# A mixture-of-experts kernel: experts of ranks 12 to 15 share their token tiles with ranks 24 to 27

## The chip, the cores and the metric

One core of one Trainium2 chip. The time is device time in microseconds (us) of one execution of the whole kernel. The kernel before was timed in three runs: 305.01, 306.79 and 306.94 us, median 306.79 us.

## What is computed

1024 tokens of 512 features go through two layers. The first is a grouped convolution with a conditioning term, followed by a gated feed-forward net of octonion ternary weights. The second mixes channels with a small conditioned net and then runs a mixture of experts. Only this last part is touched by the change; cut to what matters, and in float32:

```
logits = xf @ gate_w.T                        # (1024, 32 experts)
w, idx = top_k(logits, 2); w = softmax(w)
combine = zeros((1024, 32)).at[arange, idx].add(w)
for each expert (W, b, c):                    # W is 512 x 512, c is a column of combine
    out += c[:, None] * (xf @ W.T + b)
```

So each token needs two experts: 2048 token-expert products of 512 x 512, on average 64 per expert, of very uneven number.

## The kernel before, in words

The first layer (up to some 175 us) is not touched: TensorE multiplies the hidden layer (`hidden`, L1165, and `down`, L1346), and beside it each group of 128 tokens gets its logits, its two experts and its place in an expert's queue.

**Ranks and places.** After the first 512 tokens the 32 experts are ranked by how many of these tokens chose them (`rank_experts`, `order_experts`). From then on an expert is known by its rank; rank 0 is the fullest. A table `TILES` (L93) says statically which ranks stand in which tile. A tile is 128 gathered tokens (128 partitions), and an entry `(p0, w, rank, pos)` says: `w` tokens from partition `p0` belong to `rank`, beginning at its place `pos`. In the kernel before there are 23 tiles:

- tiles 0 to 3 and 4 to 7: ranks 0 to 7, two ranks of 64 places side by side, twice (called pairs here),
- tile 8: places 128 to 159 of ranks 0 to 3, four groups of 32 (quads),
- tiles 9 to 16: ranks 8 to 15, one rank of 128 places each (full tiles),
- tiles 17 to 20: ranks 16 to 23, two ranks of 64 places each (pairs),
- tiles 21 and 22: ranks 24 to 31, four ranks of 32 places each (quads).

Tokens for which the table has no place would be computed in a loop behind the static tiles (`todo`, `pe.Fori`), two tiles at a time.

**What one tile takes.** GpSimd gathers its rows from `y_tab` (`gather_tile`, L519); TensorE transposes the four 128 x 128 blocks (`transposes`, L1283); VectorE copies them to `xT` (`xt_evac`, L902); TensorE multiplies (`product`, L1298 to L1312); ScalarE evacuates and weighs (`evac`, L694); GpSimd scatters the rows to `r_tab` (`scatter`, L527). `product(t)` loops over the four 128-row chunks of the contraction, and inside a chunk over the groups of the tile:

```
for c in range(c0, c1):
    for p0, w, r, _ in TILES[t]:
        v = mm(RS[t % 2][p0:p0 + w], xT[t % 2][:, c, p0:p0 + w], wbuf[buffer(r)][:, c], ...)
```

The stationary operand is the tokens of the group (128 rows by `w` columns), the moving one the expert's weights, 512 columns. A group of `w` tokens thus uses `w` of the 128 columns of TensorE's array, from column `p0` on. TensorE's order in this stage is written out by hand: transposes of tile t + 1, then the product of tile t (L1374 to L1422).

**Weights.** An expert's weights are 1 MB (128 partitions x 2048 float32). There are 16 buffers; rank r below 16 uses buffer r, and the others reuse them by the table `SECOND`. SyncE issues the loads in `load_w` (L420), in the order of the ranks; ranks 12 to 31 are loaded in one run (L465). A load into a buffer in its second use first waits until the product of the last tile that reads its first content is done (`released`, `r_mm`, L426). What stands behind such a wait on SyncE is issued only afterwards. `load_recs` (L429) loads the records (token number, row of the result, weight) for each run of tiles of one form, listed in `RECS`.

Behind the last tile, SyncE waits for the scatters, loads `parts` from `r_tab` (L489), VectorE adds them to `acc` (L1046, L1047) and ScalarE's queue writes `out`.

Of the kernel before, what the change touches and what calls it, by code (L numbers as in the profile page):

```python
# [31 lines left out]

F32 = mybir.dt.float32
F32R = mybir.dt.float32r
# [3 lines left out]
ALU = mybir.AluOpType  # L38
# [3 lines left out]
P = 128  # L42
NB, CH, D = 32, 32, 512
TOK = NB * CH
# [13 lines left out]
E = 32  # L58
DC = D // P
U = 8  # L60
NW = 2 * U
EARLY, MIDDLE, SOON = 3, 9, 12
# [5 lines left out]

CHUNKS = TOK // P
XMAX = 32  # L70
assert 2 * TOK // P + E // 2 <= XMAX
PADROW = 1 << 20

NA, QUAD, PAIR = 16, P // 4, P // 2
SPLIT, NQ, FULL, PAIRS, QUADS = 8, 4, 8, 4, 2
FIRST = SPLIT // 2
AT_EXTRA = FIRST + SPLIT // 2
AT_FULL = AT_EXTRA + 1  # L80
FIRST_B = AT_FULL + FULL
AT_QUADS = FIRST_B + PAIRS
TS = AT_QUADS + QUADS
assert SPLIT + FULL == NA and NA + 2 * PAIRS + 4 * QUADS == E and NA <= NW


def pairs(rank, pos):
    return [[(PAIR * q, PAIR, rank + i + PAIRS * q, pos) for q in range(2)] for i in range(PAIRS)]
# [4 lines left out]
TILES = (pairs(0, 0) + pairs(0, PAIR)  # L93
         + [[(QUAD * q, QUAD, q, P) for q in range(NQ)]]
         + [[(0, P, SPLIT + i, 0)] for i in range(FULL)]
         + pairs(NA, 0)
         + [[(QUAD * q, QUAD, NA + 2 * PAIRS + i + QUADS * q, 0) for q in range(4)] for i in range(QUADS)])
assert len(TILES) == TS
RECS = (FIRST, AT_EXTRA, AT_FULL, FIRST_B, AT_QUADS, TS)
SECOND = (4, 5, 6, 7, 0, 1, 2, 3) + tuple(range(8, NA))  # L100


def buffer(rank):

    return rank if rank < NA else SECOND[rank - NA]


def released(b):

    return max(t for t in range(FIRST_B) if any(g[2] == b for g in TILES[t])) + 1  # L110


C_ID = 0
# [30 lines left out]
def build_adaln_ffn(nc, a):  # L144
    ctx = ExitStack()
    with ctx:
# [105 lines left out]
        cnt, incl, excl = (counts[:, i:i + 1] for i in range(3))  # L252
# [27 lines left out]
        rank_c, is_a, cap, gap_c = (cols[:, i:i + 1] for i in range(4))  # L280
# [37 lines left out]
        def sem(name):  # L318
            return ctx.enter_context(nc.semaphore(name))
# [29 lines left out]
            sem(s) for s in ("cnt_mm", "more_done", "incl_mm", "before_done", "list_mm", "todo_done"))  # L349
        recs_in = [sem(f"recs_in{g}") for g in range(len(RECS))]  # L350
        hist_mm, rank_done, order_mm, order_done, offset_done = (sem(s) for s in ("hist_mm", "rank_done", "order_mm", "order_done", "offset_done"))
# [28 lines left out]
        def recs_group(t):  # L380

            g = next(i for i, end in enumerate(RECS) if t < end)
            return recs_in[g], 16 * len(TILES[t])
# [19 lines left out]
        def _(sp):  # L403
# [16 lines left out]
            def load_w(r):  # L420

                b = buffer(r)
                e = sp.value_load(order[0:1, r:r + 1], min_val=0, max_val=E - 1)
                if r >= NA:
                    sp.wait_ge(w_in[b], 16)
                    sp.wait_ge(r_mm, released(b))  # L426
                sp.dma_start(wbuf[b][:], a["w"][bass.ds(e, 1)].rearrange("a p c d -> p (a c) d")).then_inc(w_in[b], 16)

            def load_recs(g):  # L429

                t0, t1 = RECS[g - 1] if g else 0, RECS[g]
                for p0, w, r, pos in TILES[t0]:
                    sp.dma_start(recs[p0:p0 + w, t0:t1], slots_v[pos:pos + w, r:r + t1 - t0]).then_inc(recs_in[g], 16)
# [28 lines left out]
            sp.wait_ge(recs_out, 2 * NT * 16)  # L462
            for g in range(1, len(RECS)):
                load_recs(g)
            for r in range(SOON, E):  # L465
                load_w(r)


            def load_further(r, c, u):
# [4 lines left out]
            with sp.If(bodies > 0):  # L474
                with sp.Fori(1, bodies + 1) as g:
                    for u in range(XU):
                        e = sp.value_load(todo[0:1, bass.ds(g * XU + (u - XU), 1)], min_val=0, max_val=E - 1)
                        c = sp.value_load(todo[0:1, bass.ds(g * XU + (u + XMAX - XU), 1)], min_val=0, max_val=CHUNKS)
                        r = sp.value_load(todo[0:1, bass.ds(g * XU + (u + 2 * XMAX - XU), 1)], min_val=0, max_val=E - 1)
# [238 lines left out]
        def _(dve):  # L718
            chain = [0]

            def link(*results):

                for ins in results:
                    chain[0] += 1
                    ins.then_inc(dve_chain, 1)
                dve.wait_ge(dve_chain, chain[0])
# [178 lines left out]
            for half in range(2):  # L905
                for c in range(HC):
                    n = half * HC + c
# [85 lines left out]
            link(nc.vector.tensor_scalar(cap, rank_c, float(SPLIT), -1.0, ALU.is_lt, ALU.mult))  # L993
            link(nc.vector.scalar_tensor_tensor(cnt, gap_c, cap, cnt, ALU.mult, ALU.add))

            link(nc.vector.tensor_scalar(is_a, rank_c, float(NA), None, ALU.is_lt))
            link(nc.vector.tensor_scalar(cap, rank_c, float(NQ), float(QUAD), ALU.is_lt, ALU.mult))
            link(nc.vector.scalar_tensor_tensor(cap, is_a, float(P - PAIR), cap, ALU.mult, ALU.add))
            link(nc.vector.tensor_scalar(excl, rank_c, float(NA + 2 * PAIRS), float(PAIR - QUAD), ALU.is_lt, ALU.mult))
            link(nc.vector.tensor_tensor(cap, cap, excl, ALU.add))  # L1000
            link(nc.vector.tensor_scalar(cap, cap, float(QUAD), None, ALU.add))

            link(nc.vector.tensor_scalar(junk[0:E, 0:8], cf[0:E, C_THR:C_THR + 8], cnt, 0.0, ALU.is_lt, ALU.add, accum_out=more[:]))
# [46 lines left out]
        def _(pe):  # L1050
# [247 lines left out]
            def product(t, c0, c1):  # L1298

                if c0 == 0:  # L1300
                    pe.wait_ge(xt_done, t + 1)
                    if t >= 2:
                        pe.wait_ge(res_done, t - 1)
                    if t < 2:
                        pe.wait_ge(h_done, 2 * HC)
                    for _, _, r, _ in TILES[t]:
                        pe.wait_ge(w_in[buffer(r)], 16 if r < NA else 32)
                for c in range(c0, c1):
                    for p0, w, r, _ in TILES[t]:
                        v = mm(RS[t % 2][p0:p0 + w], xT[t % 2][:, c, p0:p0 + w], wbuf[buffer(r)][:, c], start=(c == 0), stop=(c == DC - 1))  # L1310
                if c1 == DC:
                    v.then_inc(r_mm, 1)  # L1312
# [242 lines left out]
```

## Time and profile before

| | us |
|---|---|
| median of 3 runs | 306.79 |
| the profiled execution, its own time | 306.5 |
| its span, first to last instruction | 304.6 |
| TensorE (PE) busy | 271.9 |
| VectorE (DVE) busy | 129.6 |
| ScalarE (ACT) busy | 77.1 |
| GpSimd (POOL) busy | 74.8 |

The profile is of one execution. The 1.9 us between its time and its span lie around the first and the last instruction. "Busy" of TensorE counts every microsecond in which some matmul is in flight, however much of the array it uses. PEld are its weight loads (the stationary operand), which run beside matmuls. A float32 matmul of the program appears as two records. Idle time of an engine that is not the bottleneck costs nothing.

### The profile page before, as it was taken

To read this page: it belongs to the slowest core of one execution; us is meant where nothing else is said; L and a number is where in the kernel's file an instruction comes from. 1 tells how busy PE (TensorE), PEld (TensorE's weight loads), DVE (VectorE), ACT (ScalarE), POOL (GpSimd) and SP (SyncE) were. 2 spreads that over 40 slices of the span, in tenths; PEclk is the share of its full clock that TensorE was granted. 3 is DMA by queue.
4 is the path that set the end of the run, shared out by engine and by line. 5 is a ranking of instruction groups with operands and counts; after the bars stand their busy time and mean duration, and the time that the engine had idled before them with its cause. 6 is when DMAs were issued, how large, how long until landed. Compare 5 with 4: busy or idle time off the path is not lost.

```text
span 304.6 us, 4189 instructions
## 1 busy us (share of the span) xinstructions
PE 271.9 (89%) x1468; PEld 164.7 (54%) x1468; DVE 129.6 (43%) x375; ACT 77.1 (25%) x138; POOL 74.8 (25%) x75
## 2 busy tenths in 40 slices
PE   7968999999999999999999999969999999999000
PEld 3335677688777778788877744323344454333000
DVE  1366757766713334665404454044432111010085
ACT  1263755334111134333211122100111111111000
POOL 0440700000000000037051233374444555422100
PEclk9999999999999999999999999979999999999855
DMA  7990000000000100082199729379999999840398
GB/s 264 390 320 0 1 2 0 3 0 2 0 34 34 37 36 0 2 315 100 12 343 407 295 48 346 125 252 392 411 389 421 415 418 398 329 182 35 127 398 346
DMA packets 17269, 58.10 MB, mean 191 GB/s; under 512 B 4272, under 2 KB 5968, under 8 KB 12896
## 3 DMA queue, kind: packets, MB, share of 16 engines
q1 hardware_dynamic: 11616, 46.84, 39.9%
q0 software_dynamic: 4192, 8.43, 7.8%
q10 hardware_dynamic: 1440, 2.56, 2.2%
q8 instruction: 12, 0.20, 0.3%
q14 instruction: 9, 0.07, 0.1%
HBM read 51.23 MB, written 10.85 MB: 204 GB/s over the span
## 4 chain that ended last, share of the span: by engine, by line
PE 78%; DMA 10%; DVE 4%; issue 3%; ACT 2%; SPq 1%; POOL 1%; ACTq 0%; POOLq 0%; DVEq 0%
PE bank L1165 26%; PE bank L1310 22%; PE bank L1346 13%; DMA parts<-r_tab 4%; PE bank L1283 3%; PE bank L1059 3%; PE bank L1220 2%; PE bank L1241 2%; DMA cf<-in_cf 2%; DMA slots<-kept,sid 1%; DMA yg<-y_tab,recs 1%; PE bank L1227 1%; SPq L489 1%; PE bank L1069 1%; POOL slots L512 1%
## 5 line engine op out<-in xcount | busy, mean ns | idle before, releaser
L1310 PE MATMUL bank<-wbuf,xT 128*64 128x512 f32 (+2 forms) x352 | 85.4, 604 | 0.0
L1310 PEld LDWEIGHTS bank<-wbuf,xT 128*64 128x64 f32 (+2 forms) x352 | 27.1, 141 | 40.0 <-issue 39.7
L512 POOL DMA_INDIRECT slots<-kept,sid x16 | 15.9, 991 | 123.6 <-DVE sid L869 120.5
L902 DVE COPY xT<-bank 128x512 f32<-128x512 f32 x23 | 15.9, 691 | 55.7 <-PE bank L1283 55.7
L1346 PE MATMUL bank<-md,hhi 128*128 128x512 f32 x88 | 38.4, 437 | 0.0
L694 ACT ACTIVATE res<-bank,recs 128x512 f32<-128x512 f32 x23 | 15.8, 687 | 82.2 <-PE bank L1310 82.2
L1165 PE MATMUL bank<-y0hi,mg 128*128 128x512 f32 x88 | 35.2, 411 | 1.4 <-ACT y0hi L576 1.4
L1346 PE MATMUL bank<-md,hlo 128*128 128x512 f32 x88 | 34.5, 392 | 0.0
L1165 PE MATMUL bank<-y0hi,mu 128*128 128x512 f32 x88 | 33.7, 396 | 0.7 <-DVE mu L767 0.7
L1165 PE MATMUL bank<-y0lo,mg 128*128 128x512 f32 x88 | 33.7, 394 | 0.2 <-DVE y0lo L763 0.2
L527 POOL DMA_INDIRECT r_tab<-res,recs x23 | 23.3, 1012 | 42.3 <-ACT res L694 41.1
L1165 PE MATMUL bank<-y0lo,mu 128*128 128x512 f32 x88 | 33.6, 393 | 0.0
L824 DVE TENSOR_TENSOR htmp<-bank,stmp 128x512 f32<-128x512 f32 x22 | 15.2, 691 | 31.3 <-PE bank L1165 20.6
L519 POOL DMA_INDIRECT yg<-y_tab,recs x23 | 23.5, 1020 | 19.0 <-DMA recs<-slots 12.6
L1283 PEld LDWEIGHTS bank<-cf,yg 128*128 128x128 f32 x92 | 10.7, 144 | 18.0 <-issue 16.2
L622 ACT ACTIVATE hhi<-htmp 128x512 fp32r<-128x512 f32 x22 | 13.9, 630 | 23.4 <-DVE htmp L824 23.4
L1165 PEld LDWEIGHTS bank<-y0hi,mg 128*128 128x128 f32 x88 | 16.5, 188 | 6.0 <-issue 2.7
L618 ACT ACTIVATE stmp<-bank,small 128x512 f32<-128x512 f32 x22 | 15.2, 690 | 16.4 <-PE bank L1165 16.3
L1165 PEld LDWEIGHTS bank<-y0hi,mu 128*128 128x128 f32 x88 | 16.5, 188 | 4.7 <-ACT mu L594 1.1
L1346 PEld LDWEIGHTS bank<-md,hhi 128*128 128x128 f32 x88 | 16.6, 188 | 4.2 <-issue 1.4
L1346 PEld LDWEIGHTS bank<-md,hlo 128*128 128x128 f32 x88 | 16.6, 189 | 4.1 <-issue 1.4
L1165 PEld LDWEIGHTS bank<-y0lo,mg 128*128 128x128 f32 x88 | 16.4, 188 | 3.9 <-DVE y0lo L763 0.6
(183 smaller groups left out, 286.5 us busy)
## 6 DMA issues: line engine op xcount, KB each, us to landing
wbuf<-in_w SPq DMA_DIRECT2D x32, 1024.0 KB, 11.5
parts<-r_tab SPq DMA_DIRECT2D x8, 512.0 KB, 6.5
acc<-in_x SPq DMA_DIRECT2D x1, 2048.0 KB, 15.3
y_tab<-yv SPq DMA_DIRECT2D x8, 256.0 KB, 2.2
out<-acc ACTq DMA_DIRECT2D x8, 256.0 KB, 5.8
base<-in_base SPq DMA_DIRECT2D x3, 352.0 KB, 7.6
xp_first<-in_xp SPq DMA_DIRECT2D x1, 1040.0 KB, 7.5
xp_second<-in_xp SPq DMA_DIRECT2D x1, 1040.0 KB, 9.6
```

The lines of the kernel that those rows point to most:

```text
L512: pool.indirect_dma_start(out=slots, out_offset=bass.IndirectOffsetOnAxis(ap=sid[:, j, k:k + 1], axis=0), in_=rec[:, j, k], in_offset=None ...
L519: pool.indirect_dma_start(out=yg[b][:], out_offset=None, in_=y_tab[0:HALF] if first else y_tab, in_offset=bass.IndirectOffsetOnAxis(ap=rec ...
L527: pool.indirect_dma_start(out=r_tab, out_offset=bass.IndirectOffsetOnAxis(ap=recs[:, slot, 1:2].bitcast(U32), axis=0), in_=res[b][:], in_o ...
L618: nc.scalar.activation(stmp[:, n % 2], G[n % 2][:], ACT.Silu, scale=wsc[:, 0:1]).then_inc(silu_done, 1)
L622: nc.scalar.activation(hhi[:, n % HC], htmp[:, n % 2], ACT.Copy).then_inc(hhi_done, 1)
L694: nc.scalar.activation(res[b][:], bank_[:], ACT.Copy, scale=recs[:, slot, 2:3].bitcast(F32)).then_inc(res_done, 1)
L824: nc.vector.tensor_tensor(htmp[:, n % 2], UU[n % 2][:], stmp[:, n % 2], ALU.mult).then_inc(h_done, 1)
L902: nc.vector.tensor_copy(xT[half_][:].rearrange("p c t -> p (c t)"), bank_[:]).then_inc(xt_done, 1)
L1165: v = mm(bank_[:], tab[:, r, n % HC], (y0hi, y0lo)[part][:, r, HALF * half:HALF * (half + 1)], start=(r == 0 and part == 0), stop=(r == R ...
L1283: v = nc.tensor.transpose(bank_[:, P * c:P * (c + 1)], yg[b][:, P * c:P * (c + 1)], ident)
L1310: v = mm(RS[t % 2][p0:p0 + w], xT[t % 2][:, c, p0:p0 + w], wbuf[buffer(r)][:, c], start=(c == 0), stop=(c == DC - 1))
L1346: v = mm(DN[j % 2][:], h[:, c, P * t:P * (t + 1)], md[:, c], start=(c == 0 and part == 0), stop=(c == HC - 1 and part == 1))
```

## The change

Ranks 12 to 15 get 96 places instead of 128. Their tiles (13 to 16) have three groups: 64 and 32 places of rank 12 + i, and in the last 32 partitions the 32 places of rank 24 + i. Ranks 24 to 27 need no quads tile any more, so that one quads tile (ranks 28 to 31) is left, and 22 tiles in all: the forms are 8 pairs, 1 quads, 4 full, 4 of three groups, 4 pairs, 1 quads. The weights from rank 12 on are loaded in the order in which the tiles use them (12, 24, 13, 25, 14, 26, 15, 27, 16, 20, 17, 21, ...), and `SECOND` gives second uses of buffers in that order. VectorE computes the new capacities with two instructions more. `most_chunks` and its assert run on the host while the kernel is built and put nothing on the chip.

```
+SPLIT, NQ, FULL, MOST, PAIRS, QUADS = 8, 4, 4, 4, 4, 1
-SPLIT, NQ, FULL, PAIRS, QUADS = 8, 4, 8, 4, 2
...
          + [[(0, P, SPLIT + i, 0)] for i in range(FULL)]
+         + [[(0, PAIR, NF + i, 0), (PAIR, QUAD, NF + i, PAIR), (P - QUAD, QUAD, NA + 2 * PAIRS + i, 0)] for i in range(MOST)]
          + pairs(NA, 0)
-         + [[(QUAD * q, QUAD, NA + 2 * PAIRS + i + QUADS * q, 0) for q in range(4)] for i in range(QUADS)])
+         + [[(QUAD * q, QUAD, NA + 2 * PAIRS + MOST + i + QUADS * q, 0) for q in range(4)] for i in range(QUADS)])
-RECS = (FIRST, AT_EXTRA, AT_FULL, FIRST_B, AT_QUADS, TS)
-SECOND = (4, 5, 6, 7, 0, 1, 2, 3) + tuple(range(8, NA))
+RECS = (FIRST, AT_EXTRA, AT_FULL, AT_MOST, FIRST_B, AT_QUADS, TS)
+USED = list(dict.fromkeys(r for tile in TILES for _, _, r, _ in tile))
+SECOND = dict(zip((r for r in USED if r >= NA), (4, 5, 6, 7, 0, 1, 2, 3) + tuple(range(8, NA))))
...
-            for r in range(SOON, E):
-                load_w(r)
+            for r in USED:
+                if r >= SOON:
+                    load_w(r)
...
-            link(nc.vector.tensor_scalar(is_a, rank_c, float(NA), None, ALU.is_lt))
+            link(nc.vector.tensor_scalar(is_a, rank_c, float(NF), None, ALU.is_lt))
             link(nc.vector.tensor_scalar(cap, rank_c, float(NQ), float(QUAD), ALU.is_lt, ALU.mult))
-            link(nc.vector.scalar_tensor_tensor(cap, is_a, float(P - PAIR), cap, ALU.mult, ALU.add))
-            link(nc.vector.tensor_scalar(excl, rank_c, float(NA + 2 * PAIRS), float(PAIR - QUAD), ALU.is_lt, ALU.mult))
-            link(nc.vector.tensor_tensor(cap, cap, excl, ALU.add))
+            link(nc.vector.scalar_tensor_tensor(cap, is_a, float(QUAD), cap, ALU.mult, ALU.add))
+            for below_ in (NA, NA + 2 * PAIRS):
+                link(nc.vector.tensor_scalar(excl, rank_c, float(below_), float(QUAD), ALU.is_lt, ALU.mult))
+                link(nc.vector.tensor_tensor(cap, cap, excl, ALU.add))
```

On TensorE, at tiles 12 and 13, this stands in the kernel before (L1283 are transposes, L1310 products; wbuf12 holds the weights of rank 12, bank0 to bank3 are PSUM banks; the last column is partitions x elements of the result):

```order
L1310 MATMUL bank3<-wbuf10_113,xT1_97 128x512 x4
L1283 MATMUL bank1<-cf_125,yg5_120 128x128 x4
L1310 MATMUL bank2<-wbuf11_114,xT0_96 128x512 x4
L1283 MATMUL bank0<-cf_125,yg6_121 128x128 x4
L1310 MATMUL bank3<-wbuf12_115,xT1_97 128x512 x4
L1283 MATMUL bank1<-cf_125,yg7_122 128x128 x4
```

and this in the changed one, whose lines are numbered 22 higher there (wbuf4 now holds rank 24):

```order
L1305 MATMUL bank0<-cf_125,yg6_121 128x128 x4
L1332 MATMUL bank3<-wbuf12_115,xT1_97 64x512
L1332 MATMUL bank3<-wbuf12_115,xT1_97 32x512
L1332 MATMUL bank3<-wbuf4_87,xT1_97 32x512
L1332 MATMUL bank3<-wbuf12_115,xT1_97 64x512
L1332 MATMUL bank3<-wbuf12_115,xT1_97 32x512
L1332 MATMUL bank3<-wbuf4_87,xT1_97 32x512
```

Four matmuls of 128 tokens became four times three, of 64, 32 and 32 tokens in turn; the same holds for tiles 14 to 16.

On SyncE, the loads behind the records, before (wbuf4 takes rank 16; ISA and TENSOR_LOAD rows read the expert's number and wait):

```order
L427 DMA wbuf12_115<-in_w 128x2048
L423 TENSOR_LOAD order_142
L423 ISA x2
L427 ISA
L427 DMA wbuf13_116<-in_w 128x2048
L423 TENSOR_LOAD order_142
L423 ISA x2
L427 ISA
L427 DMA wbuf14_117<-in_w 128x2048
```

and in the changed kernel, 20 lines higher (wbuf4 takes rank 24):

```order
L447 DMA wbuf12_115<-in_w 128x2048
L443 TENSOR_LOAD order_142
L443 ISA x2
L447 ISA
L447 DMA wbuf4_87<-in_w 128x2048
L443 TENSOR_LOAD order_142
L443 ISA x2
L447 ISA
L447 DMA wbuf13_116<-in_w 128x2048
L443 TENSOR_LOAD order_142
```

The load into wbuf4, which waits for the product of tile 4, now stands ahead of those into buffers 13, 14 and 15, which wait for nothing.

## Rows read from the trace of the kernel before

**Rows 1.** The page: span, busy time, clock and DMA slices, chain by engine.

```profile
span 304.6 us, 4189 instructions
...
PE 271.9 (89%) x1468; PEld 164.7 (54%) x1468; DVE 129.6 (43%) x375; ACT 77.1 (25%) x138; POOL 74.8 (25%) x75
...
PEclk9999999999999999999999999979999999999855
DMA  7990000000000100082199729379999999840398
...
PE 78%; DMA 10%; DVE 4%; issue 3%; ACT 2%; SPq 1%; POOL 1%; ACTq 0%; POOLq 0%; DVEq 0%
```

**Rows 2.** Busy time by stretch, 210 to 282 us.

```profile
210.00:230.00 20.00, 20.00 (x124) 7.64 (x121) 9.31 (x40) 2.75 (x4) 9.63 (x10) 1.00 1.00 402
230.00:258.00 28.00, 28.00 (x90) 13.85 (x88) 4.84 (x7) 5.01 (x8) 14.34 (x15) 1.00 1.02 413
258.00:275.00 17.00, 17.00 (x86) 6.07 (x88) 2.92 (x5) 3.21 (x5) 5.06 (x5) 1.00 0.64 252
```

Columns: stretch and its length; busy time (and instructions) of PE, PEld, DVE, ACT, POOL; granted clock of TensorE; DMA share; GB/s.

**Rows 3.** The chain that ended last, pieces in order of time.

```profile
254.25 3.44 PE bank L1310 x8
257.68 0.44 PE bank L1283 x4
258.12 3.58 PE bank L1310 x16
...
270.63 3.58 PE bank L1310 x16
274.21 0.59 PE bank L1283 x4
274.80 7.05 PE bank L1310 x64
```

Columns: start, length (us), what, records.

**Rows 4.** Weight loads in time: a pair tile, a quads tile, a full tile.

```profile
220.25 0.14 PEld L1310 LDWEIGHTS bank<-wbuf,xT 128*64 128x64 f32 x2 [0.29 <-issue]
220.68 0.14 PEld L1310 LDWEIGHTS bank<-wbuf,xT 128*64 128x64 f32 x2 [0.29 <-issue]
...
223.68 0.13 PEld L1310 LDWEIGHTS bank<-wbuf,xT 128*32 128x32 f32 x4 [0.30 <-issue]
224.11 0.13 PEld L1310 LDWEIGHTS bank<-wbuf,xT 128*32 128x32 f32 x4 [0.30 <-issue]
...
229.12 0.19 PEld L1310 LDWEIGHTS bank<-wbuf,xT 128*128 128x128 f32 x1 [0.24 <-issue]
229.55 0.19 PEld L1310 LDWEIGHTS bank<-wbuf,xT 128*128 128x128 f32 x1 [0.24 <-issue]
```

**Rows 5.** Line 1310, all its matmul records: duration min/median/max in ns.

```profile
L1310 PE MATMUL bank<-wbuf,xT x352: 592/592/1112, 177.5 to 281.2; 128*64 128x512 f32 x96, 128*32 128x512 f32 x48, 128*128 128x512 f32 x32
```

**Rows 6.** Weight loads of ranks 12, 16 and 31: issue, and time to landing.

```profile
L427 SPq DMA_DIRECT2D wbuf<-in_w x1: 362/362/362, 200.5 to 200.5; - x1
...
DMA to landing us min/median/max: 7.4/7.4/7.4
...
L427 SPq DMA_DIRECT2D wbuf<-in_w x1: 333/333/333, 208.1 to 208.1; - x1
...
DMA to landing us min/median/max: 14.2/14.2/14.2
...
L427 SPq DMA_DIRECT2D wbuf<-in_w x1: 333/333/333, 257.9 to 257.9; - x1
...
DMA to landing us min/median/max: 16.9/16.9/16.9
```

**Rows 7.** Single instructions in order of time, on SyncE's queue, VectorE and TensorE.

```profile
192.92 6.79 SPq L433 DMA_DIRECT2D recs<-slots  x13
...
216.79 0.15 DVE L1006 SCALAR_TENSOR_TENSOR more<-more,small 32x1 f32<-32x1 f32 x1
...
222.22 0.22 PE L1410 MATMUL bank<-more,cf 32*32 32x1 f32 x2
```

More of the change, by code:

```diff
@@ L31 @@
 from contextlib import ExitStack
+import itertools
 F32 = mybir.dt.float32
@@ L70 @@
 XMAX = 32
-assert 2 * TOK // P + E // 2 <= XMAX
 PADROW = 1 << 20
 NA, QUAD, PAIR = 16, P // 4, P // 2
-SPLIT, NQ, FULL, PAIRS, QUADS = 8, 4, 8, 4, 2
+SPLIT, NQ, FULL, MOST, PAIRS, QUADS = 8, 4, 4, 4, 4, 1
 FIRST = SPLIT // 2
@@ L80, with most_chunks @@
 AT_FULL = AT_EXTRA + 1
-FIRST_B = AT_FULL + FULL
+AT_MOST = AT_FULL + FULL
+FIRST_B = AT_MOST + MOST
+NF = SPLIT + FULL
 AT_QUADS = FIRST_B + PAIRS
 TS = AT_QUADS + QUADS
-assert SPLIT + FULL == NA and NA + 2 * PAIRS + 4 * QUADS == E and NA <= NW
+assert NF + MOST == NA and NA + 2 * PAIRS + MOST + 4 * QUADS == E and NA <= NW
+MIN_B = [P - QUAD + 1] * MOST + [PAIR + 1] * 2 * PAIRS + [QUAD + 1] * (MOST + 4 * QUADS)
+def most_chunks(level):
+    budget, budget_b = 2 * TOK - NF * level, len(MIN_B) * level + TOK
+    of_b = list(itertools.accumulate(sorted(MIN_B + [P + 1 - m for m in MIN_B] + [P] * XMAX), initial=0))
+    of_a = list(itertools.accumulate([max(1, P + 1 - level)] * NF + [P] * XMAX, initial=0))
+    return max(n_b + max(n for n, cost in enumerate(of_a) if cost <= budget - cost_b)
+               for n_b, cost_b in enumerate(of_b) if cost_b <= min(budget, budget_b))
+assert max(most_chunks(level) for level in range(TOK // E + 1)) <= XMAX
 def pairs(rank, pos):
@@ L95 @@
          + [[(0, P, SPLIT + i, 0)] for i in range(FULL)]
+         + [[(0, PAIR, NF + i, 0), (PAIR, QUAD, NF + i, PAIR), (P - QUAD, QUAD, NA + 2 * PAIRS + i, 0)] for i in range(MOST)]
          + pairs(NA, 0)
-         + [[(QUAD * q, QUAD, NA + 2 * PAIRS + i + QUADS * q, 0) for q in range(4)] for i in range(QUADS)])
+         + [[(QUAD * q, QUAD, NA + 2 * PAIRS + MOST + i + QUADS * q, 0) for q in range(4)] for i in range(QUADS)])
 assert len(TILES) == TS
-RECS = (FIRST, AT_EXTRA, AT_FULL, FIRST_B, AT_QUADS, TS)
-SECOND = (4, 5, 6, 7, 0, 1, 2, 3) + tuple(range(8, NA))
+RECS = (FIRST, AT_EXTRA, AT_FULL, AT_MOST, FIRST_B, AT_QUADS, TS)
+USED = list(dict.fromkeys(r for tile in TILES for _, _, r, _ in tile))
+SECOND = dict(zip((r for r in USED if r >= NA), (4, 5, 6, 7, 0, 1, 2, 3) + tuple(range(8, NA))))
 def buffer(rank):
-    return rank if rank < NA else SECOND[rank - NA]
+    return rank if rank < NA else SECOND[rank]
 def released(b):
-    return max(t for t in range(FIRST_B) if any(g[2] == b for g in TILES[t])) + 1
+    return max(t for t in range(TS) if any(g[2] == b for g in TILES[t])) + 1
 C_ID = 0
```

## The prediction

> **What bounds the kernel now.** I first read the page, for where the span is spent. TensorE is busy 271.9 of 304.6 us and holds 78% of the chain that ended last [rows 1]. The slices of DMA show a second thing: in the stage of the experts (slices 28 to 34) the DMA engines are as full as TensorE. So I took that stage in stretches. From 210 to 275 us TensorE is busy in every microsecond, at a granted clock of 1.00 (2.4 GHz), while the DMA share is 1.00 and 1.02 at 402 and 413 GB/s until 258 us and falls to 0.64 only then [rows 2]. The chain in order of time tells which of the two ends last: it runs without a gap through TensorE's transposes (L1283) and products (L1310), tile after tile, to 281.85 us [rows 3]. What lies behind (evacuation, scatter, parts, sums, some 23 us) the change does not touch. The limit of this stage is thus the sum of TensorE's tile times, and whatever the change does to that sum moves the end one for one, as long as weights arrive in time.
>
> **The price of a tile by its form.** The chain has it directly [rows 3]. A full tile is 0.44 us of transposes and 3.44 of product, 3.88 in all. A pair tile is 0.59 and 3.58, 4.17 in all. Two quads tiles in a row are 7.05, after 0.59 of transposes. Two things follow.
>
> First, the streaming time is the same for all forms. A product has two records for each matmul of the program (x8 for four matmuls of a full tile, x16 for eight of a pair). In a full tile one weight load starts every 0.43 us, in a pair tile two together, in a quads tile four together [rows 4]. So groups of one width in different columns of the array run beside each other, each tile is 8 rounds of 0.43 us (3.44), and width that isn't used is simply lost.
>
> Second, the pair tile costs 0.29 us more than the full one, and there the shape of the matmul changes twice: from 128 columns (transposes) to 64 and back. Between full products and transposes, both 128 wide, it doesn't change, and nothing is lost. That is 0.145 us for each change of shape. A single matmul record lasts 592 ns where records follow each other every 430 [rows 4, 5], so 0.16 us of each is its way through the array, normally hidden under the next one. The price of a change of shape is just about this: the array runs empty before a matmul of another width starts. And it does so although the first group of a pair uses columns 0 to 63, where a 128 wide matmul would have followed without a gap. I read this as a wait for the whole array, not for the columns the new matmul needs.
>
> **The change part by part.**
>
> 1. Tiles 13 to 16 lose their uniform width. In each of four chunks stand a matmul 64 wide and two 32 wide. The two of 32 run together, as quads do. Whether the 64 wide one runs beside them, no row of before shows: there, matmuls of different width never stood in one tile. Lower bound: it does, the tile is 8 rounds and two changes of shape, the 4.17 of a pair. Upper bound: nothing in the tile runs together and the shape changes at each of the 16 records of streaming, worked out below at 9.8. I take the value that follows from the second reading above: the 64 wide matmul and the 32 wide ones exclude each other. Then a chunk is 2 rounds for the 64 wide (two records) and 2 for the two 32 wide together, 4 x 4 = 16 rounds = 6.88 us. The shape changes 9 times: in from the transposes, between the widths 4 + 3 times, back to the transposes: 9 x 0.145 = 1.31. With 0.44 of transposes the tile takes 8.63 us, 4.75 more than the full tile it replaces. Four of them: +19.0 us.
>
>  The Trainium skill, TensorEngine Tiling (Array Packing), Key Properties, says this outright: changing the tiling mode, not just the tile, drains the TensorE, while tiles of one mode run independently. The rows agree at 128 to 64 (0.145 us). The Trainium skill, TensorE: Matmul & The Clock Gate, Part 3, speaks only of packed matmuls on separate column strips starting some 4 ns apart; by that rule alone the three groups would overlap and the sum would be that of the first rival below.
>
> 2. One quads tile goes: its product 3.44, its transposes 0.44, and one change of shape (between the last pair and the last quads the transposes drop out, so two changes become one) 0.145: -4.0 us. Its gather, evacuation and scatter go too, beside TensorE.
>
> 3. The loads of weights in another order, with waits for the release of buffers 4 to 7 ahead of the free buffers 13 to 15. Behind the waiting load on SyncE stand all later loads; tiles wait for them. Before, four loads were issued from 200.5 us on and the fifth at 208.1, when tile 4 was done; the first landed after 7.4 us, the fifth after 14.2, the last, issued at 257.9, after 16.9 [rows 6]. The long landings are a queue four to five loads deep. Now one load goes at 200.5 and the next at 208, so the DMA engines lose a few microseconds of work there. With tiles 13 to 16 at 8.63 us this costs nothing: ranks 12 and 24 are needed at 242.6 us (258.12 less four full tiles), more than 30 us later, and the last load, released by tile 16 near 277 us, has some 17 us (four pair tiles) until the last product, where a queue that is empty lands it in the 7.4 of the first. If TensorE is as fast as in the first rival, the cover is gone; priced there.
>
> 4. One issue of records more on SyncE, 6.79 / 13 = 0.52 us, ahead of loads that are early [rows 7]: 0. Two DVE instructions more of 0.15 us: the last of that chain ran at 216.79, and TensorE takes its result in a small matmul at 222.22, behind the product of tile 7 [rows 7]: 0.
>
> 5. If ranks 12 to 15 had over 96 tokens, or 24 to 27 over 32, the loop behind the tiles would run. The reference's routing of its inputs, ranked by the first 512 tokens, gives 89, 65, 57, 58 and 26, 30, 28, 28. It doesn't run: 0.
>
> **The sum**, on the profiled execution: span 304.6 + 19.0 - 4.0 = 319.6, and with the 1.9 us around it 321.5. The median of the runs shown is 0.3 above the profiled execution; I leave that out. Forecast 321.5 us.
>
> **Rivals.**
>
> *No drain between widths.* The three groups overlap, a new tile costs 4.17, +0.29 each, +1.2 in all; with -4.0 TensorE would be done 2.9 us earlier and the time 303.6. Here the weights come in: the last product would start at 274.21 + 1.2 + 0.145 = 275.5 us, and the last weights landed at 257.9 + 16.9 = 274.8 with a saturated queue [rows 2, 3, 6]. One gather less gives back 0.6 us of DMA, the hole near 205 us takes 2 to 3. So the last load lands near 276.5 us and TensorE waits about 1 us: 304.6. For it: the column groups are disjoint, and quads show that groups are independent. Against it: 0.145 us lost where column 0 alone had no reason to wait. It is the case on the other side (not slower). It decides if the new product takes 3.6 instead of 8.2 us; not slower than now needs a tile under 4.9 us.
>
> *Exclusion without the emptying.* The widths take turns, but at no price per change inside a tile: 6.88 + 0.29 + 0.44 = 7.6, +3.7 x 4 - 4.0: 317.4. Against it, again the 0.145.
>
> *Turns at each record.* If the two records of each matmul are taken in turn across the groups (first all first halves, then all second ones), 16 rounds have 17 changes: 6.88 + 2.47 + 0.44 = 9.8, +5.9 x 4 - 4.0 = +19.6: 326.1. The four loads that start together in a quads tile [rows 4] are compatible with it.
>
> **How the numbers follow.** Forecast 0.68, no drain 0.20, exclusion without emptying 0.05, turns at each record 0.06, else 0.01. The forecast's own range is 317 to 326: from its neighbour without the price to that with the price doubled. The range of 8 in 10 reaches down to half of the first rival: 304.3 to 326. A measurement of this kernel can tell about 1% (3 us) from no change. Faster by over 1% (under 303.7): a quarter of the first rival, 0.05. Within 1%: the rest of it, 0.15. Slower: 0.80.
>
> **What would show it.** In the chain after, the products of tiles 13 to 16 are pieces of 24 records; the forecast wants 8.2 us each, the first rival 3.6, the others 7.2 and 9.3. Weight loads of 64 columns and of 32 should stand apart by 0.86 + 0.145 us, not together. All other tiles keep their times, TensorE's clock stays 1.00, and the last product starts without waiting. It is wrong if a tile of three groups is near 4.2 us, or if TensorE waits for weights.

## The result: 4.9% slower, and the profile after

The changed kernel took 320.8 us (median of 4 runs, 319.86 to 321.75) against 306.1 us for the kernel before (4 runs). The ratio is 1.049, with a 95% interval of 1.0455 to 1.0525. The forecast was 321.5 us; the profiled execution ran 321.75 us with a span of 319.9.

The page of the changed kernel (its first lines, the clock and DMA slices, the chain by engine) answers to [rows 1]:

```profile
span 319.9 us, 4242 instructions
...
PE 285.8 (89%) x1496; PEld 161.6 (51%) x1496; DVE 129.1 (40%) x376; ACT 76.4 (24%) x137; POOL 73.2 (23%) x73
...
PEclk9599999999999999999999999799999999999855
DMA  7970000000000000630997292799999985421398
...
PE 79%; DMA 9%; DVE 4%; issue 3%; ACT 2%; SPq 1%; POOL 1%; ACTq 0%; POOLq 0%; DVEq 0%
```

TensorE is busy 13.9 us more and still has 89% of the span: by the busy share alone nothing has changed. DMA, full over slices 28 to 34 before, is now full only to slice 32 and falls to 0.8 and 0.5 in the two after it (256 to 272 us), while TensorE works to 297 us: it is no longer near the bound. The same kernel in stretches (columns as in [rows 2]):

```profile
210.00:230.00 20.00, 20.00 (x123) 7.73 (x120) 9.91 (x42) 2.75 (x4) 9.56 (x10) 1.00 1.00 400
...
242.00:276.50 34.50, 34.50 (x115) 7.14 (x114) 2.77 (x4) 2.75 (x4) 8.76 (x9) 1.00 0.76 298
276.50:292.00 15.50, 15.50 (x76) 5.62 (x77) 2.77 (x4) 2.75 (x4) 4.00 (x4) 1.00 0.29 103
```

From 242 to 276.5 us TensorE is "busy" all the time, at clock 1.00, and does four tiles in it, where before four full tiles took 15.5 us. Busy means here that some matmul is in flight, in half of the columns at a time. Where the time went is in the chain in order of time, which answers to [rows 3]:

```profile
238.59 0.44 PE bank L1305 x4
239.02 3.44 PE bank L1332 x8
242.46 0.44 PE bank L1305 x4
242.89 7.94 PE bank L1332 x24
250.83 0.59 PE bank L1305 x4
251.42 7.94 PE bank L1332 x24
...
276.41 0.59 PE bank L1305 x4
277.00 3.58 PE bank L1332 x16
...
289.51 7.20 PE bank L1332 x48
```

The product of a tile of three groups takes 7.94 us, that of a full tile 3.44 as before. All the others keep their times too (pair 3.58, transposes 0.44 and 0.59). How the 7.94 come about is told by the weight loads in time, in the first of these tiles (answering to [rows 4]):

```profile
242.82 0.19 PEld L1332 LDWEIGHTS bank<-wbuf,xT 128*64 128x64 f32 x2 [0.17 <-issue]
243.82 0.14 PEld L1332 LDWEIGHTS bank<-wbuf,xT 128*32 128x32 f32 x4 [0.81 <-issue]
244.81 0.19 PEld L1332 LDWEIGHTS bank<-wbuf,xT 128*64 128x64 f32 x2 [0.84 <-issue]
245.81 0.14 PEld L1332 LDWEIGHTS bank<-wbuf,xT 128*32 128x32 f32 x4 [0.81 <-issue]
```

The 64 wide group's two loads and the 32 wide groups' four alternate, 0.99 us apart. Two rounds of 0.43 are 0.86, and 0.13 goes at each change. While the loads of one width run, none of the other does.

### The profile page after: what moved, and what is told of

Its sections match the earlier page's. It is cut to its first block, busy times and chain, and to the rows that moved or that the text cites. A ratio compares the mean times of both kernels' runs of the same rounds, so it can differ in the third digit from the quotient of the medians.

```text
span 319.9 us, 4242 instructions
## 1 busy us (share of the span) xinstructions
PE 285.8 (89%) x1496; PEld 161.6 (51%) x1496; DVE 129.1 (40%) x376; ACT 76.4 (24%) x137; POOL 73.2 (23%) x73
## 4 chain that ended last, share of the span: by engine, by line
PE 79%; DMA 9%; DVE 4%; issue 3%; ACT 2%; SPq 1%; POOL 1%; ACTq 0%; POOLq 0%; DVEq 0%
PE bank L1332 26%; PE bank L1187 25%; PE bank L1368 13%; DMA parts<-r_tab 4%; PE bank L1305 3%; PE bank L1081 3%; PE bank L1242 2%; PE bank L1263 2%; DMA cf<-in_cf 2%; DMA slots<-kept,sid 2%; SPq L510 1%; DMA yg<-y_tab,recs 1%; PE bank L1249 1%; PE bank L1091 1%; POOL slots L533 1%
## 5 line engine op out<-in xcount | busy, mean ns | idle before, releaser
L1332 PE MATMUL bank<-wbuf,xT 128*64 128x512 f32 (+2 forms) x384 | 100.0, 610 | 0.0
L1332 PEld LDWEIGHTS bank<-wbuf,xT 128*64 128x64 f32 (+2 forms) x384 | 25.7, 133 | 56.5 <-issue 56.2
L923 DVE COPY xT<-bank 128x512 f32<-128x512 f32 x22 | 15.2, 691 | 70.1 <-PE bank L1305 65.6
L715 ACT ACTIVATE res<-bank,recs 128x512 f32<-128x512 f32 x22 | 15.1, 687 | 97.7 <-PE bank L1332 85.0
L548 POOL DMA_INDIRECT r_tab<-res,recs x22 | 22.3, 1014 | 58.7 <-ACT res L715 57.5
L540 POOL DMA_INDIRECT yg<-y_tab,recs x22 | 22.5, 1023 | 19.3 <-DMA recs<-slots 13.2
L643 ACT ACTIVATE hhi<-htmp 128x512 fp32r<-128x512 f32 x22 | 13.9, 630 | 23.0 <-DVE htmp L845 20.9
L1305 PEld LDWEIGHTS bank<-cf,yg 128*128 128x128 f32 x88 | 9.6, 140 | 18.5 <-issue 18.4
```

What stands on the lines that cost most here:

```text
L540: pool.indirect_dma_start(out=yg[b][:], out_offset=None, in_=y_tab[0:HALF] if first else y_tab, in_offset=bass.IndirectOffsetOnAxis(ap=rec ...
L548: pool.indirect_dma_start(out=r_tab, out_offset=bass.IndirectOffsetOnAxis(ap=recs[:, slot, 1:2].bitcast(U32), axis=0), in_=res[b][:], in_o ...
L643: nc.scalar.activation(hhi[:, n % HC], htmp[:, n % 2], ACT.Copy).then_inc(hhi_done, 1)
L715: nc.scalar.activation(res[b][:], bank_[:], ACT.Copy, scale=recs[:, slot, 2:3].bitcast(F32)).then_inc(res_done, 1)
L923: nc.vector.tensor_copy(xT[half_][:].rearrange("p c t -> p (c t)"), bank_[:]).then_inc(xt_done, 1)
L1305: v = nc.tensor.transpose(bank_[:, P * c:P * (c + 1)], yg[b][:, P * c:P * (c + 1)], ident)
```

## The experiments

Eight kernels ran. The kernel before was run beside each of them; ratios are to those runs.

**All four groups 32 wide.** In `product`, tiles 13 to 16 only; tiles, weights and arithmetic are those of the changed kernel:

```
+                groups = [(p0, w, r) for p0, w, r, _ in TILES[t]]
+                if AT_MOST <= t < FIRST_B:
+                    groups = [(p, QUAD, r) for p0, w, r in groups for p in range(p0, p0 + w, QUAD)]
                 for c in range(c0, c1):
-                    for p0, w, r, _ in TILES[t]:
+                    for p0, w, r in groups:
```

> The changed kernel, but in tiles 13 to 16 the 64 tokens of ranks 12 to 15 are multiplied as two groups of 32, so that all four groups of the tile are 32 wide. Same arithmetic, same tiles, 32 records per product instead of 24. Theory (different widths exclude each other, and each change of width empties the array): the product becomes that of a quads tile, 3.44 to 3.6 us instead of 7.94, the tile 4.2 us; 4 x 4.36 = 17.4 us less than 320.8, so 303.4 us if weights are in time, up to 305 if the last product waits for them. Rival (three of the groups read the same weights rank 12 to 15, or three groups of a tile are slow for another reason than their widths): the product stays above 6 us and the time above 314 us.

Measured: 304.9 us (10 runs), ratio 1.0004 (0.9967 to 1.0041). The chain of this kernel:

```profile
240.67 3.57 PE bank L1335 x32
244.24 0.59 PE bank L1305 x4
244.83 3.57 PE bank L1335 x32
...
257.28 19.28 DMA wbuf<-in_w
276.56 0.14 issue
276.69 6.64 PE bank L1335 x32
```

The same product with 32 records instead of 24 takes 3.57 us instead of 7.94. So it was neither the number of groups (four here, three there) nor the weights that several of them read, but the mixture of widths. The gain of 2.9 us that TensorE's sum would have given was not there, though: the last product waited for the last weights, which were issued at 257.28 and landed after 19.28 us. TensorE's waits in this stage are one row:

```profile
PE bank L1335 <- DMA wbuf<-in_w: 3.3, 1, 3.3
```

and after that wait its last product took 6.64 us; the same product at full clock takes 3.67 in the run with free buffers first, below. The stretches of the last pair, of the wait and of the last product show the granted clock (the third number from the end):

```profile
269.75:273.40 3.65, 3.65 (x17) 1.06 (x16) 0.69 (x1) 0.30 (x1) 0.98 (x1) 1.00 0.44 179
273.40:276.70 3.30, 0.01 (x2) 0.04 (x2) 0.00 (x0) 0.69 (x1) 0.98 (x1) 0.88 0.12 48
276.70:283.40 6.70, 6.60 (x32) 1.55 (x32) 0.00 (x0) 0.00 (x0) 0.00 (x0) 0.55 0.04 16
```

It fell at the end of the wait, from 1.00 to half (1.2 GHz), so a wait of 3.3 us cost another 3.0 behind it. I had expected a wait of about 1 us. This is one execution, the slowest of the ten (303.58 to 307.95 us). With the 64 wide group alone (below) and the loads in the same order, the last product waited 1.6 us and then ran at clock 1.00 (3.68 us).

**Two turns.** In `product`, all chunks of one width, then all of the next:

```
+                turns = [[g for g in groups if g[1] == w] for w in dict.fromkeys(g[1] for g in groups)]
+                for turn in turns:
+                    for c in range(c0, c1):
+                        for p0, w, r in turn:
```

> The changed kernel, but in tiles 13 to 16 all four chunks of the 64 wide group come first and then all four chunks of the two 32 wide groups: one change of width inside the product instead of seven. Same arithmetic. Theory (exclusion, and about 0.13 us for each change): still 16 rounds of 0.43, product 6.88 + 0.13 = 7.0 us instead of 7.94, the tile 7.6; 4 x 0.9 = 3.7 us less, 317.1 us. Rival A (the changes cost nothing, the product is long for another reason): 7.94 as before, 320.8 us. Rival B (the groups can overlap, and only the turn taking at each chunk prevents it): the 32 wide ones run beside the 64 wide one, product near 3.6 us, 303 to 305 us.

Measured: 316.7 us (2 runs), ratio 1.0381 (1.0308 to 1.0454). The chain, and the weight loads of the first such tile:

```profile
240.81 7.13 PE bank L1335 x24
247.95 0.59 PE bank L1305 x4
```

```profile
243.37 0.14 PEld L1335 LDWEIGHTS bank<-wbuf,xT 128*64 128x64 f32 x1 [0.29 <-issue]
244.32 0.14 PEld L1335 LDWEIGHTS bank<-wbuf,xT 128*32 128x32 f32 x4 [0.81 <-issue]
244.78 0.12 PEld L1335 LDWEIGHTS bank<-wbuf,xT 128*32 128x32 f32 x2 [0.31 <-issue]
```

The product is 7.13 us: six changes fewer save 0.81, 0.135 each. The first 32 wide loads wait until the 64 wide group is through, although they belong to other columns and depend on nothing of it. The total alone would not decide against rival B, since in this order all the 64 wide matmuls stand ahead of all the 32 wide ones; the border does: had the two widths been able to overlap, the 32 wide loads would have come with or one round (0.43 us) behind the last 64 wide one, and they come 0.95 us behind it. So rival B is out there, and in the changed kernel, where the widths alternate, the 7.94 us and the loads show the same. Rival A is out by the 7.13 us.

**The 64 wide group alone.** Product of tiles 13 to 16 cut to its first group (`groups = groups[:1]`).

> The changed kernel, but in tiles 13 to 16 only the 64 wide group is multiplied; places 64 to 95 of ranks 12 to 15 and all of ranks 24 to 27 are left out of the product. Theory: the 64 wide group alone takes 8 rounds of 0.43, product 3.58 us, so that the two 32 wide groups' share of the 7.94 is the same 8 rounds again and the seven inner changes (7.94 - 3.58 - 3.44 = 0.92, 0.13 each); time 303.4 to 305 us. Rival (the groups do overlap, and the product is bound by something else that all three share): leaving out half the columns frees far less, product over 5 us.

Measured: 305.75 us (one run, so no interval). The chain:

```profile
241.71 3.58 PE bank L1335 x8
245.29 0.59 PE bank L1305 x4
```

Half the columns alone take 3.58 us, as much as a pair that fills them all. The 7.94 are thus 3.58 for the 64 wide group, 3.44 for the two 32 wide ones (8 rounds of 0.43, not measured by themselves), and 0.92 for seven inner changes, 0.13 each. The time was above the 303.4 to 305 expected: the last product waited 1.6 us for the last weights here too (loads in the same order as with four groups of 32).

**Loads in order of use, in the kernel before.** Its 23 tiles, `for r in USED` in place of `for r in range(SOON, E)`, and `SECOND` in that order.

> The kernel before, with its 23 tiles, but the weights from rank 16 on loaded in the order of use (16, 20, 17, 21, ...) and their second buffers given out in that order. It tests the loads' part of the change alone, without tiles of three groups; ranks 12 to 15 are still loaded first, into free buffers. Theory: TensorE waits for no weights in this stage, so nothing moves: 306.1 us, within 1 us. Rival (order of the loads matters for the end, through contention with gathers or a late last weight): the time moves by more than 1 us.

Measured: 305.08 us (10 runs), ratio 0.9993 (0.9967 to 1.002). No difference, as expected: there TensorE waits for no weights either way. The loads of ranks 12 to 15 stay first here, so this run says nothing of the hole that the changed kernel's order makes.

**Free buffers first.** The kernel with four groups of 32, and the weights of ranks 12 to 15 loaded ahead of the others:

```
-            for r in USED:
+            for r in sorted(USED, key=lambda r: r >= NA):
```

> The run with four groups of 32 in tiles 13 to 16, and the weights of ranks 12 to 15, whose buffers are free, loaded first and only then the rest in order of use. In the run before it, the last product waited 3.3 us for weights that landed at 276.6 and then ran at half clock (6.64 us instead of 3.44). Theory (the hole in the loads behind the wait for buffer 4 costs 2 to 3 us of a saturated DMA): the last landing moves forward by 2 to 3 us, the wait shrinks to under 1 us, the half clock behind it goes, the time is 301.5 to 303.5 us. Rival (the last landing is set by the release of the last buffers and the queue behind them, not by the hole): the wait stays 3 us, the time 304 to 306 us.

Measured: 303.42 us (12 runs), ratio 0.9947 (0.9925 to 0.997): 1.6 us less than the kernel before beside it (305.02 us) and 1.5 less than the run with four groups of 32. The first is small, but its interval lies under 1. The chain has no wait before the last product, and no half clock in it:

```profile
271.36 3.58 PE bank L1335 x16
274.94 0.02 issue
274.96 3.67 PE bank L1335 x32
```

What the hole in the loads was is in the stretches. The same two stretches, of the run with four groups of 32 in the changed kernel's load order:

```profile
205.00:210.00 5.00, 5.00 (x30) 1.65 (x26) 3.00 (x5) 0.69 (x1) 1.86 (x3) 1.00 0.85 303
210.00:230.00 20.00, 20.00 (x121) 8.17 (x118) 8.39 (x40) 3.44 (x5) 8.54 (x9) 1.00 1.00 401
```

and with free buffers first:

```profile
205.00:210.00 5.00, 5.00 (x30) 1.74 (x28) 1.46 (x3) 0.69 (x1) 1.85 (x3) 1.00 1.01 387
210.00:230.00 20.00, 20.00 (x123) 7.66 (x120) 9.25 (x41) 2.75 (x4) 9.76 (x10) 1.00 1.01 414
```

(387 - 303) GB/s x 5 us and (414 - 401) GB/s x 20 us are 0.7 MB, 1.7 us of DMA at 400 GB/s. DMA stays full until 262 us (share 1.01 from 258 to 262), so nothing makes this up till then.

That these 1.7 us are what moved the last landing is argued, not shown. From 262 us on the DMA share falls (0.83, 0.63 and 0.39 in stretches of 4 us, with four groups of 32), while the last load is still on its way. With free buffers first the last load was issued at 258.8 us, 1.5 us later than the 257.28 of the run with four groups of 32, and was there when TensorE wanted it at 274.94, against 276.56: so the landing did come earlier. But TensorE also came 1.5 us later in this profiled execution (274.94 against 273.40), which takes away nearly half of the 3.3 us of waiting by itself. That the order helps is shown by the times of the two kernels, 302.12 to 304.43 us in 12 runs against 303.58 to 307.95 in 10; how much of it is the hole is not.

The gain is also smaller than TensorE's sum. From the start of product 13 to the end of the last product the profiled execution takes 36.4 us against 39.2 before [rows 3], 2.8 less, and the medians differ by 1.6. Where the other 1.2 us went, no run shows.

**One and two loads ahead of the records.** `SOON` 13 and 14 instead of 12, in the kernel above.

> As the run with free buffers first, and the load of rank 12 issued ahead of the wait for the records, near 185 us, when DMA has room. Theory (DMA-bound until the last weights): 2.6 us (1 MB at some 400 GB/s) less to move behind 200 us, no wait left at the last product, the end set by TensorE alone: 2.9 us under before, 301 to 303 us. Rival (it delays the records and gathers that tile 4 waits for near 200 us): no better or slower than the run without it by up to 2.6 us.

Measured: 305.13 us (12 runs), ratio 1.0005 (0.9984 to 1.0025): slower by 1.7 us than the kernel without it, the rival's case.

> As the last, with the load of rank 13 ahead of the records too. Theory: nothing more to gain, since TensorE already sets the end; within 1 us of the run with rank 12 alone. Rival (gathers of tile 4 and 5 wait behind two loads): slower by 1 to 3 us, with the idle time of TensorE before tile 4's transposes grown by as much.

Measured: 306.48 us (10 runs), ratio 1.0051 (1.0022 to 1.008). The rival again, by its own sign, though only just: the kernel with one load ahead is 1.35 us faster, and their two intervals touch. TensorE's waits of each, from 190 us on, with free buffers first, with one load ahead, and with two:

```profile
PE bank L1305 <- DMA yg<-y_tab,recs: 2.6, 2, 1.5
```

```profile
PE bank L1305 <- DMA yg<-y_tab,recs: 3.7, 2, 3.1
```

```profile
PE bank L1305 <- DMA yg<-y_tab,recs: 4.7, 1, 4.7
```

The last of them waits 0.7 us more ahead of the next transposes, which the profile puts down to "issue". The transposes ahead of product 4 wait for their gathers, and each weight load ahead makes that wait longer. With one load ahead product 13 starts 2.3 us later than without it (244.55 against 242.21): 1.1 of these are the wait, and 0.9 are product 4 (5.62 us against 4.71), which runs partly at half clock behind it. The last products wait for no weights in any of the three, so nothing was left at the end that could have given it back.

**The changed kernel with free buffers first.** Its mixed widths kept.

> The changed kernel with its matmuls of 64 and 32 left as they are, and only the loads of ranks 12 to 15 put ahead of the others. Theory (in the changed kernel TensorE alone sets the end, and the hole in the loads is hidden by tiles of 8.5 us): products 13 to 16 stay at 7.94 us, no wait for weights, 320.8 us within 1 us, or 1.05 times the kernel before. Rival (the loads are a part of the 15 us lost): 2 us or more faster, 318.8 us or less.

Measured: 319.08 us (3 runs), ratio 1.0454 (1.0428 to 1.0479), beside 1.049 (1.0455 to 1.0525) for the changed kernel. Its chain from tile 13 on:

```profile
240.49 7.94 PE bank L1332 x24
...
287.11 7.20 PE bank L1332 x48
```

From the start of product 13 to the end of the last it takes 53.8 us, like the changed kernel (296.71 - 242.89). No wait for weights was there to be removed. The time itself fell between the two forecasts: 319.08 us is 1.7 below 320.8, more than the 1 us allowed and less than the rival's 2. The two profiled executions differ ahead of tile 13, by 2.4 us; 1.5 of these are product 4, 3.58 us here and 5.11 in the changed kernel, partly at half clock behind the wait for the gather. Whether the loads have a share in the rest is left open: the two intervals overlap. The ratios differ by 0.4 points of the 4.9; at the far ends of their intervals it would be 1.0. Either way nearly all of the loss stays without the hole.

## Why the prediction was right, step by step

**What bounds the kernel.** Right: the end moved by TensorE's sum. Product 13 began at 242.89 us against 242.6 before, the last product ended at 296.71 against 281.85: 14.9 later, of a span 15.3 longer. The rest lies behind the last product. By the terms below the 14.9 are 18.6 for the four tiles, -4.0 for the quads tile and 0.3 for the later start; the forecast sum was 15.0. So the time came out right with its terms, and not by errors that cancel.

**The price of a tile of three groups** was forecast at 8.63 us and is 7.94 + 0.59 = 8.53. The term was right in kind and a little too high: I priced a change of shape at 0.145, taken from half of 0.29 at the border between 128 and 64 columns; between 64 and 32 it is 0.13 to 0.135. Four tiles cost 18.6 us instead of 19.0. That different widths exclude each other, which no row of before showed, is shown by the weight loads, by the border in the two turns, by the four groups of 32 and by the 64 wide group alone. That the array runs empty at a change fits the 0.13 us, near the 0.16 of [rows 4, 5]; it is the reading I gave it and no run separates it from another fixed price.

**The quads tile that goes**: forecast -4.0. The last pair, its transposes and the quads were 3.58 + 0.59 + 7.05 = 11.22 us [rows 3] and are 7.20: -4.0.

**The loads.** The hole was there and hidden, as said. One thing in it was wrong: I counted one issue of records more, and there are three (16 against 13 in [rows 7]), since the new form has three groups and each run of tiles one issue for each group. SyncE's queue in the changed kernel:

```profile
193.74 8.52 SPq L453 DMA_DIRECT2D recs<-slots  x16
203.03 11.94 SPq L447 DMA_DIRECT2D wbuf<-in_w  x5
```

The load of rank 12 went out at 203.03 us instead of 200.5 (0.8 of that because the records' issues began later, 193.74 against 192.92). It cost nothing, for the reason given: the tiles of 8.5 us hide it. The last load was issued at 276.6 us (forecast 277) and the last product began about 293.

**The two instructions more on VectorE, and the loop behind the tiles**: nothing, as said.

**The rivals.** "No drain between widths" is what the kernel with four groups of 32 plays: I gave it 304.6 us, it measured 304.9. Its pieces were less good than its sum: the wait for weights was 3.3 us, not 1, and the clock behind it, which I had put at nothing, cost 3.0 more in the profiled execution, the slowest of its ten. What the waits were in the other nine no run shows, so the agreement of 304.9 with 304.6 may be in part luck. "Exclusion without the emptying" fails at 0.13 us for each change, "turns at each record" at the weight loads, which come in twos and fours: seven changes inside a product and nine with both ends, not seventeen.

**The range.** Its upper end was to be the price of a change doubled. That is 4 x 9 x 0.145 = 5.2 us above 321.5, 326.7 and not 326; nothing hangs on it here.

## What to carry to other kernels

Groups packed side by side into TensorE's columns did not overlap here (float32, widths of 64 and 32) unless they were all of one width: splitting the 64 wide group into two of 32, beside two others of 32, took the product from 7.94 to 3.57 us. Busy share does not show it; the time per tile in the chain and the spacing of the weight loads do. And where two resources are both full, take away a little of one and look at once at the slack of the other: the last weights had been only 3.4 us ahead of their product (landed 274.8, needed 278.2 [rows 3, 6]), and the tile saved was worth nothing (304.9 us) until the free buffers were filled first (303.42).

## What the runs showed of the hardware that was not expected

- A single wait of 3.3 us of TensorE in a stage at clock 1.00 was followed by a product of 6.64 us instead of 3.67, at a granted clock of 0.55, and one of 1.6 us (the 64 wide group alone) by a product of 3.68 at 1.00. Product 4, behind the waits for two gathers near 200 us, took 5.11 us in the changed kernel and 3.58 in the last experiment. The waits alone do not tell which: 1.3 and 1.0 us stood ahead of the 3.58, and 0.9 and 1.1 us ahead of 5.28 in the kernel with two turns. The same place meets the lower clock in one profiled execution and not in another, which is 1.5 us or more between executions of these kernels.
- Packing more, narrower matmuls was free: 32 records in 3.57 us against 16 in 3.58 (pair) and 8 in 3.44 (full).
